# Perceiver layer, one core: the first key chunk on ScalarE's queue and rounded before the queries, fewer filler matmuls, variances later

**Profile.** How to read it: one execution, slowest core, us unless ns; L and a number is a source line. 1 busy time by engine, 2 the same in 40 slices (tenths; PEclk the granted TensorE clock), 3 DMA queues, 4 the chain that set the end, 5 groups by cost and what they waited for, 6 DMA issues and landing times.

```text
span 112.1 us, 2387 instructions
## 1 busy us (share of the span) xinstructions
PE 105.8 (94%) x901; PEld 86.2 (77%) x901; DVE 63.7 (57%) x210; ACT 65.2 (58%) x146; POOL 45.1 (40%) x52
## 2 busy tenths in 40 slices
PE   6998999999999999999999989998998999999981
PEld 6965788888899999999899966777766887234760
DVE  0679744446664242944248878989978774022131
ACT  4287568897678979641539951299942063721200
POOL 7057999999999993100000022000003944000000
PEclk9999999999999999999999999999999999999998
DMA  3999999995099880000000069988985000000003
GB/s 78 309 396 415 412 409 405 414 420 206 6 327 424 374 374 6 0 0 3 6 0 0 0 193 398 526 386 374 538 386 208 0 0 6 0 0 0 6 0 94
DMA packets 4026, 22.69 MB, mean 202 GB/s; under 512 B 560, under 2 KB 1072, under 8 KB 3632
## 3 DMA queue, kind: packets, MB, share of 16 engines
q1 hardware_dynamic: 3872, 22.49, 50.2%
q10 hardware_dynamic: 144, 0.07, 0.2%
HBM read 22.29 MB, written 0.26 MB: 201 GB/s over the span
## 4 chain that ended last, share of the span: by engine, by line
PE 84%; DVE 10%; issue 2%; ACT 1%; POOL 1%
PE bank L916 8%; PE bank L989 7%; PE bank L993 7%; PE bank L991 7%; PE bank L1293 6%; PE bank L977 6%; PE bank L950 6%; PE bank L1308 3%; PE bank L1052 3%; PE bank L941 3%; PE bank L938 3%; PE bank L937 3%; PE bank L942 3%; DVE k_lo L497 2%; PE bank L1317 2%
## 5 line engine op out<-in xcount | busy, mean ns | idle before, releaser
L409 POOL TENSOR_TENSOR rstd<-vareps,power 128x1 f32<-128x1 f32 x6 | 3.6, 613 | 43.4 <-DVE vareps L477 43.4
L989 PE MATMUL bank<-v_hi,p_hi 128*128 128x258 f32 x64 | 19.5, 304 | 0.0
L526 DVE TENSOR_TENSOR p_lo<-bank,p_hi 128x512 fp32r<-128x512 f32 x16 | 11.0, 690 | 13.7 <-ACT p_hi L774 13.5
L993 PE MATMUL bank<-v_hi,p_lo 128*128 128x258 f32 x64 | 18.1, 283 | 0.0
L991 PE MATMUL bank<-v_lo,p_hi 128*128 128x256 f32 x64 | 18.0, 282 | 0.0
L424 POOL TENSOR_TENSOR v_lo<-v_raw,v_hi 128x1024 fp32r<-128x1024 f32 x8 | 17.3, 2209 | 0.0
L822 ACT ACTIVATE aprobs<-biased,nmax 128x128 f32<-128x128 f32 (+1 forms) x32 | 14.1, 445 | 3.6 <-DVE nmax L581 3.6
L514 DVE TENSOR_SCALAR_CACHE_REDUCE sS<-bank 128x512 f32<-128x512 f32 x16 | 11.0, 690 | 8.5 <-PE bank L950 8.0
L774 ACT ACTIVATE p_hi<-bank 128x512 fp32r<-128x512 f32 x16 | 9.5, 594 | 7.4 <-PE bank L977 7.1
L767 ACT ACTIVATE sS<-sS,shift,rstd 128x512 f32<-128x512 f32 x16 | 12.4, 807 | 0.6 <-DVE shift L521 0.6
L989 PEld LDWEIGHTS bank<-v_hi,p_hi 128*128 128x128 f32 x64 | 12.1, 189 | 0.2 <-DVE p_lo L526 0.2
(11 more groups left out here) (165 smaller groups left out, 206.7 us busy)
## 6 DMA issues: line engine op xcount, KB each, us to landing
wup_sb<-w_up SPq DMA_DIRECT2D x2, 4096.0 KB, 17.6
v_raw<-ctx_v SPq DMA_DIRECT2D x8, 512.0 KB, 7.5
wdn_sb<-w_down SPq DMA_DIRECT2D x1, 4096.0 KB, 13.6
k_raw<-ctx_t SPq DMA_DIRECT2D x7, 512.0 KB, 5.8
wqkv_sb<-w_qkv SPq DMA_DIRECT2D x1, 768.0 KB, 9.1
k_raw<-ctx_t SPq DMA_DIRECT2D x2, 256.0 KB, 3.6
x_sb<-x_in SPq DMA_DIRECT2D x1, 256.0 KB, 2.8
wproj_sb<-w_proj SPq DMA_DIRECT2D x1, 256.0 KB, 9.2
```

Source lines behind the costliest of these rows:

```text
L526: nc.vector.tensor_tensor(p_lo[:, n % 2].rearrange("p n q -> p (n q)"), t_bank[n % 2][:, :], p_hi[:, n % 2].rearrange("p n q -> p (n q)"). ...
L989: nc.tensor.matmul(o_bank[b][:, 0:VC], p_hi[:, n % 2, m], v_hi[:, i, m], start=(i == 0 and m == 0), stop=False)
L993: last = nc.tensor.matmul(o_bank[b][:, 0:VC], p_lo[:, n % 2, m], v_hi[:, i, m], start=False, stop=(i == NCH - 1 and m == NT - 1))
```

**Starting point.**

| what | value |
|---|---|
| median of three runs | 114.48 us |
| the profiled execution's own time | 114.27 us |
| span of the profiled execution | 112.1 us |
| TensorE matmul busy (PE) | 105.8 us, 94% |
| VectorE, ScalarE, GpSimd busy | 63.7, 65.2, 45.1 us |
| share of PE in the chain that ended last | 84% |
| granted TensorE clock, mean | 0.996 of full speed |
| TensorE's wait for `k_lo` of VectorE, near 11 us | 0.53 us |
| GpSimd's two `rstd` operations, from 5.77 us | 1.45 us together |
| GpSimd's share of the key splits after chunk 2, one chunk | 2.4 us |

**Computes.**

```python
def _layernorm(x, axis=-1, eps=1e-05):
    m = jnp.mean(x, axis=axis, keepdims=True)
    v = jnp.var(x, axis=axis, keepdims=True)
    return (x - m) / jnp.sqrt(v + eps)

# x is (1, 256, 256), ctx_1024 is (1, 4096, 256)
scores = jnp.einsum('bqd,bkd->bqk', _layernorm(x), ctx_1024)
x = x + jnp.einsum('bqk,bkd->bqd', jax.nn.softmax(scores, axis=-1), ctx_1024)
x = x + _L0_attn_ref(_layernorm(x), w_attn, w_proj)     # 16 heads, causal, ALiBi
x = x + _L0_ffn_ref(_layernorm(x), Wg, W1, W2, W3)      # 8 experts, 32 tokens each
```

**Modification.** Four things change, and no arithmetic. The two loads of key chunk 0 move from SyncE's queue, where they stood behind x, to ScalarE's. ScalarE rounds both halves of chunk 0 before both query blocks; before, it took them in turn. Ten fillers at the start become eight, and one more stands behind the turned rows of block 0. VectorE adds epsilon to the variances (which lets GpSimd make `rstd`) after the four splits of chunk 0 and the queries, where it did so before them.

```diff
-WARM_BEFORE_NORM_0 = 10
+WARM_BEFORE_NORM_0 = 8
...
             sync.dma_start(x_sb[:, :, :], x).then_inc(x_loaded, 16)
-            for k in range(KC):
-                sync.dma_start(k_raw[0][:, k], ctx_t[0, :, k]).then_inc(k_first_loaded[k], 16)
             for i in range(1, KBUF):
                 load_k(i)
...
-            for b in range(TB):
-                variance_of(b)
-
...
             split_k_half(0, 0)
             queries_lo(0)
             split_k_half(0, 1)
             queries_lo(1)
+            for b in range(TB):
+                variance_of(b)
...
-            first_half(0)
-            queries_hi(0)
-            first_half(1)
-            queries_hi(1)
+
+            for k in range(KC):
+                scalar.dma_start(k_raw[0][:, k], ctx_t[0, :, k]).then_inc(k_first_loaded[k], 16)
+            for k in range(KC):
+                first_half(k)
+            for b in range(TB):
+                queries_hi(b)
...
             for b in range(TB):
                 pe.wait_ge(xc_ready, b + 1)
                 rows_T(ln0_ps, b, qT_in_psum)
+                if b == 0:
+                    keep_warm(banks[7], 1, zeros)
```

**After the run.** Run time went up by 2.2%.

The changed kernel takes 117.85 us, the median of five executions (117.05 to 118.98), against 114.84 us before (five, 114.25 to 115.18). The ratio is 1.0221 with a 95% interval of 1.0177 to 1.0264: slower, with the 2% mark inside the interval. The ratio is taken from undisturbed executions alone, the median from all five, so the two don't divide out exactly. The profiled execution took 117.15 us with a span of 115.1 us, 3.0 us more than before.

What follows compares the result with a forecast made beforehand. TensorE, 94% busy, was taken as the bound. Two terms gave a gain of 0 to 1.2 us, capped at 0.4 us unless GpSimd's splits moved too; 0.5 us was taken as kept, so 114.0 us, range 113.2 to 114.8.

Steps and rivals of the forecast that it cites:

- Two fillers fewer ... end at 4.72, so the turned rows come 0.9 us sooner.: At the start: fillers hold TensorE to 5.62 us, block 0's centred rows stand ready at 4.61; eight fillers free 0.9 us.
- Sharing would put x off by up to 0.6 us.: While x loads at 377 GB/s, the 256 KB first key half beside it delays x by up to 0.6 us.
- VectorE ... no longer waits for ScalarE's rounding.: First tile's last matmul: VectorE drops 0.1 us of variances and rounding wait before second `k_lo` half; gain 0 to 0.5 us.
- Up to 0.5 us back from TensorE's wait for VectorE's `k_lo` of key chunk 1: Chunk 1's remainders: TensorE's 0.53 us wait shrinks as later `rstd` delays GpSimd's competing splits; up to 0.5 us back.
- The cap, that TensorE can't run ahead of GpSimd's `k_lo` of chunk 7,: GpSimd ends `k_lo` of chunk 7 at 24.81 us, TensorE wants it at 25.23; only 0.4 us of lead kept.
- The way to a slower kernel: x 0.6 us late, `rstd` near 10 us, GpSimd's splits 0.8 us late, TensorE waits for chunk 7: 114.9 us.

**Why the prediction was wrong.**

It forecast 114.0 us (113.2 to 114.8), a little faster; 117.85 was measured. The main cause: TensorE worked through nearly all of its first two score tiles at its lower clock level, 0.43 us for a 512-column matmul in place of 0.23, since it ran out of fillers at 4.88 us, before its pace had risen, and idled 1.12 us until x, loaded late, had been centred. With four fillers added and nothing else altered, those two tiles took 2.90 us in place of 4.99, and the kernel 115.73 us, with no execution over 116.24. The rest is the late start itself, the first score at 8.15 us instead of 6.31. It is 0.7 us between the medians (115.73 and 115.04) and 1.4 us between the traced spans (113.5 and 112.1); the kernel before was traced in an execution of 114.27 us, near its fastest. The timeline is of one execution of the changed kernel. In the other four the mean granted clock was recorded as 0.982 to 0.985, and where they lost their time no trace shows; that the four fillers cure them too is what ties them to the same cause.

Point by point:

- **"Two fillers fewer ... end at 4.72, so the turned rows come 0.9 us sooner."** The expected gain: TensorE is held by its own fillers. This step failed. It took the fillers as a cost. The end of the fillers was about right (4.88), but the rows came at 5.85 us rather than 4.61, so TensorE stood still and the rows were turned 0.54 us later than before. The prediction had no term for what fillers are there for, the pace of the matmuls behind them. With the fillers changed alone, x in time, the kernel took 114.80 us (115.04 before): no cost, and none of the hoped gain either. There the first score did start 0.34 us sooner, and its first two matmuls ran at the lower pace, so that the third tile came 0.04 us sooner.
- **"Sharing would put x off by up to 0.6 us."** Right in kind and mis-sized: x was 1.25 us late (4.83 against 3.58 us), and 0.8 to 1.05 us late in the three other traces with the loads moved. From the prediction's own numbers, 256 KB at 377 GB/s, the estimate comes to 0.7 us. Besides sharing, both queues together moved less at first, 57 and 98 GB/s where one queue had moved 164 and 389.
- **"VectorE ... no longer waits for ScalarE's rounding."** It waited longer, 0.73 us for the rounded queries. Rounding both halves first ties the queries to the second half, which landed at 7.17 us, while its queue got 0.22 of the 0.84 MB moved from 5 to 7 us. On SyncE's queue it was there by 5.75 to 6.83 us in four traces. Putting only the order back gave 116.41 us. Putting only the loads back gave 114.80 to 118.25 us, and there TensorE idled 1.78 us for the same reason, and the granted clock fell to 0.50 after it; that the one made the other isn't shown. Both put back together gave 114.88 us, the kernel before again.
- **Up to 0.5 us back from TensorE's wait for VectorE's `k_lo` of key chunk 1**, as GpSimd, held by a later `rstd`, would begin its own splits later. GpSimd began 1.55 us later, but VectorE 2.82 us later, so they ran side by side all the same: 2.56 us in place of 2.39. What came back in the third tile, 0.65 us, came because TensorE arrived so late. With the loads moved alone, variances early, they took 3.29 us and TensorE waited 1.18 us. With only the fillers and the variances changed they took 1.29 us and the wait was gone, though it was ScalarE's rounding and not `rstd` that held GpSimd.
- **The cap, that TensorE can't run ahead of GpSimd's `k_lo` of chunk 7,** never came into play here, as TensorE had no lead to lose. It did with only the fillers and the variances changed: TensorE was 0.29 us ahead at the fourth tile, and waited 0.73 us for that `k_lo` at 25.85 us.
- **The way to a slower kernel**, x 0.6 us late and a time of 114.9 us, named the right first event and stopped at its direct delay. The delay of a load turned into idle time, and that into a slower clock.

The Trainium skill, page "TensorE: Matmul & The Clock Gate", section "Part 1: The HAM clock gate", says that a gate sets the array's clock to one of two levels, 1.2 or 2.4 GHz, by how busy the array was just before. The steps of 0.43 and 0.23 us in these traces agree. By that rule a change that opens idle time among the first matmuls can be charged twice, as was measured in the changed kernel; gaps of 0.88 us (loads moved alone) and 1.06 us (loads and order put back), after the pace had risen, were charged once. The same section calls the length of the slow start "run-variable"; twenty equal filler matmuls that took 4.52 us in one trace and 3.83 us in another agree.

Open is how much of x's delay is sharing and how much the slow first microsecond of two queues. Open too is whether it is the gap as such that kept the pace low, or only that too little work had been done by then, as the four added fillers change both. In all traces here a gap before the pace had risen (0.70 and 1.12 us) went with a long slow stretch, and gaps after it (0.88, 0.98 and 1.06 us) with none; the one gap after it that a fall did follow was the longest, 1.78 us, in an execution of 117.18 us.

**What to carry to other kernels.**

Before fillers are taken away, find out what ends the wait behind them, and how late that can get: the safe number reaches the first real work, with the load at its latest. A second DMA queue made nothing land sooner here; if the first queue goes on with bulk that nobody needs yet, the urgent load on the second gets a share only, and the one it was to overtake is late too. Don't put a copy that a late load holds in front of one whose data is ready on the same engine: block 0's queries were turned before 6.7 us here, and rounded only at 7.73.

**What the runs showed of the hardware that was not expected.**

- Two queues that start together moved less than one in three of four traces: 57 and 98 GB/s in the halves of the stretch from 2.0 to 3.0 us in the changed kernel, 49 and 139 with twelve fillers, 106 and 176 with the order put back, against 164 and 389 for one queue before. With the loads moved alone the stretch from 2 to 3 us did move 268 GB/s, and x was late all the same, so the slow start doesn't explain the delay by itself.
- The column of the granted clock reads 1.00 over the first fillers and over the 0.43 us matmuls of the changed kernel, while with the loads put back it shows 0.50 for the same steps. The steps between equal matmuls are the surer sign early in a kernel.
- The second key half on SyncE's queue, in unchanged place, landed at 6.83 us in one trace and had landed by 5.75 us in another (the fillers alone). Anything tied to it inherits a microsecond of spread.
- The moment at which the pace of TensorE rises differs between executions with the same fillers: ten fillers, 20 matmuls, took 4.52 us in one trace and 3.83 us in another. Once risen, it outlasted idle gaps of 0.88 to 1.06 us in three traces.
